# A two-layer graph network on one core: clearing only part of the message tables, degrees summed on GpSimd, beta and a factor of 16 folded elsewhere

### What is the reference?

```python
h = jnp.maximum(_layernorm(x), 0.0)
# layer 1
gate = silu(edge_attr @ W1.T + b1) @ W2.T + b2 + adapt_logit        # logit from a table of pairs of node types
msg = gate * h[dst] * (cw * node_mult[dst])[:, None]                # cw: a cosine of the distance
agg = segment_sum(msg, src) / clip(segment_sum(node_mult[dst], src), 1e-08)
x = x + (layernorm(h + agg) * gamma + beta)
# layer 2
h = jnp.maximum(_layernorm(x), 0.0)
deg = segment_sum(ones, dst with self-loops); dinv = rsqrt(deg); w = dinv[row] * dinv[col]
for _ in range(5):                                                  # K = 5, ALPHA = 0.8
    hk = 0.2 * segment_sum(w[:, None] * hk[row], col) + 0.8 * h
return x + hk
```

### What was edited?

Of each bucket only the places 384 to 607 are cleared, as one transfer for each table: 16 runs of 14 places (2800 bytes) in each of 50 buckets, read from 16 partitions of `zeros` that stand 8 apart, in place of five transfers that cleared the whole table from 128 partitions. Places below 384 are taken to be written by messages; a second condition (the emptiest bucket has 384 edges or more) joins the flag that picks the branch. Beta is added to x in the set-up block instead of to the layer's output in the node block. In the node block, ScalarE turns the fp8 row into floats and GpSimd sums it by halves; VectorE begins with the division of `agg` and comes to the largest count, the flag and `dinv` only before the second layer norm. In the propagation, the factor of 16 is multiplied into `dinv` (125 x 50) and not into `yn` (125 x 2400).

```diff
--- before.py
+++ after.py
@@ -31,6 +31,7 @@
 ACC_ROWS = 6400
 MW = H + 2
 CAP = 608
+LEAST = 384
 TAB_ROWS = LO * CAP
 NTAB = HT
 K = 5
@@ -156,7 +157,7 @@
             rest, logit_parts = ssb("rest", [NEL, 3, NEL]), ssb("logit_parts", [NEL, 3, GW], BF16)
             rows = ssb("rows", [TE, LO, H + 1])
             image = ssb("image", [P, LO, 3, GW], BF16)
-            bucket_sums, fullest = ssb("bucket_sums", [LO, HT]), ssb("fullest", [LO, 1])
+            bucket_sums, fullest = ssb("bucket_sums", [LO, HT]), ssb("fullest", [LO, 2])
             one_column = ssb("one_column", [TE, 2 * LO - 1], BF16)
             window_end_i = ssb("window_end_i", [1, NB], I32)
             window_f = ssb("window_f", [1, 2, NB])
@@ -208,9 +209,7 @@
             raw_ready, col_mm, col_copied, row_copied, angle, sined = (
                 sem("raw_ready"), sem("col_mm"), sem("col_copied"), sem("row_copied"), sem("angle"), sem("sined"))
             zeroed, bucket_ready, bucket_mm = sem("zeroed"), sem("bucket_ready"), sem("bucket_mm")
-            CLEARED = -(-TAB_ROWS // P)
-            zero_cols = ACC_ROWS // P * (H + 1)
-            zero_pieces = [(c, min(c + zero_cols, CLEARED * MW)) for c in range(0, CLEARED * MW, zero_cols)]
+            RUN = (CAP - LEAST) // 16 * MW
             ways = [(n, g) for n in (0, 2, 1) for g in range(BT // 4)]
             columns = {0: src_c, 1: dst_c, 2: wt_c[:, :]}
             WEIGHTS = 6
@@ -218,9 +217,9 @@
 
             def clear(eng, tables_of):
                 for table in tables_of:
-                    for c, end in zero_pieces:
-                        eng.dma_start(table[0:CLEARED * P, :].rearrange("(p r) f -> p (r f)", p=P)[:, c:end],
-                                      zeros[:, 0:end - c]).then_inc(zeroed, 16)
+                    eng.dma_start(table[0:TAB_ROWS, :].rearrange("(j r) f -> j (r f)", r=CAP)[:, LEAST * MW:CAP * MW]
+                                  .rearrange("j (c w) -> c j w", w=RUN),
+                                  zeros[0:P:P // 16, 0:RUN].unsqueeze(1).to_broadcast([16, LO, RUN])).then_inc(zeroed, 16)
             with nc.allow_non_contiguous_dma(reason="weights of a few KB, transposed once"), nc.Block() as block:
 
                 @block.sync
@@ -256,7 +255,7 @@
                     sp.wait_ge(first_out, 16)
                     sp.dma_start(first_row[:, :], first_edges.unsqueeze(0)).then_inc(tables, 16)
                     sp.wait_ge(tables, 16 * 11)
-                    sp.wait_ge(zeroed, 16 * HT * len(zero_pieces))
+                    sp.wait_ge(zeroed, 16 * HT)
 
                 @block.gpsimd
                 def _(p):
@@ -470,6 +469,9 @@
                     v.tensor_copy(rows[:, :, H:H + 1], mult[:, :].unsqueeze(2))
                     link(v.tensor_tensor(rows[:, :, 0:H], hn[:, :, :], mult[:, :].unsqueeze(2).to_broadcast([TE, LO, H]),
                                          ALU.mult))
+                    v.wait_ge(loaded_weights, 16 * WEIGHTS)
+                    link(v.tensor_tensor(xn[:, :, :], xn[:, :, :], beta_b[0:TE, :].unsqueeze(1)
+                                         .to_broadcast([TE, LO, H]), ALU.add))
                     v.wait_ge(tile_found, 16 * (QG + 1))
                     for c in range(QG + 1):
                         link(v.tensor_scalar(below[:, 0:TE], found[:, c, :], group_node[:, c:c + 1], 0.0, ALU.is_lt,
@@ -484,8 +486,11 @@
                     v.wait_ge(bucket_mm, LO)
                     link(v.tensor_reduce(bucket_sums[:, :], ps_q[0:LO, 0:T // 4].rearrange("p (h i) -> p i h", i=HT),
                                          AX.X, ALU.add))
-                    link(v.tensor_reduce(fullest[:, :], bucket_sums[:, :], AX.X, ALU.max))
-                    link(v.tensor_scalar(flags[0:LO, 3:4], fullest[:, :], float(CAP), None, ALU.is_gt))
+                    link(v.tensor_reduce(fullest[:, 0:1], bucket_sums[:, :], AX.X, ALU.max))
+                    link(v.tensor_reduce(fullest[:, 1:2], bucket_sums[:, :], AX.X, ALU.min))
+                    link(v.tensor_scalar(flags[0:LO, 3:4], fullest[:, 0:1], float(CAP), None, ALU.is_gt))
+                    link(v.tensor_scalar(fullest[:, 1:2], fullest[:, 1:2], float(LEAST), None, ALU.is_lt))
+                    link(v.tensor_tensor(flags[0:LO, 3:4], flags[0:LO, 3:4], fullest[:, 1:2], ALU.add))
                     v.sem_inc(flags_ready, 1)
                     v.wait_ge(flag_mm, 1)
                     link(v.tensor_reduce(flag_f[:, 0:1], ps_l[0:1, 256:260], AX.X, ALU.add))
@@ -542,6 +547,8 @@
             last_row = nodes.enter_context(nc.sbuf_tensor("last_row", [DP, NG // DP, LO, GN], F8))
             last_row_f = nodes.enter_context(nc.sbuf_tensor("last_row_f", [DP, NG // DP, LO, GN], F32))
             degree = nodes.enter_context(nc.sbuf_tensor("degree", [DP, NG // DP, GN], F32))
+            half_sums = nodes.enter_context(nc.sbuf_tensor("half_sums", [DP, NG // DP, LO // 2, GN], F32))
+            row_cast, summed = sem("row_cast"), sem("summed")
             degree_rows = nodes.enter_context(nc.sbuf_tensor("degree_rows", [LO, TE], F32))
             biggest = nodes.enter_context(nc.sbuf_tensor("biggest", [DP, 1], F32))
             ps_degree = nodes.enter_context(nc.psum_tensor("ps_degree", [P, 512], F32))
@@ -564,9 +571,27 @@
 
                 @block.scalar
                 def _(a):
+                    a.wait_ge(row_in, 16)
+                    a.activation(last_row_f[:, :, :, :].rearrange("p g j d -> p (g j d)"),
+                                 last_row[:, :, :, :].rearrange("p g j d -> p (g j d)"), ACT.Copy).then_inc(row_cast, 1)
                     root(a, 2)
                     root(a, 3)
                     root(a, 4)
+
+                @block.gpsimd
+                def _(p):
+                    def add(out, a, b, n):
+                        p.tensor_tensor(out, a, b, ALU.add).then_inc(summed, 1)
+                        p.wait_ge(summed, n)
+                    p.wait_ge(row_cast, 1)
+                    add(half_sums[:, :, :, :], last_row_f[:, :, 0:25, :], last_row_f[:, :, 25:50, :], 1)
+                    add(half_sums[:, :, 0:12, :], half_sums[:, :, 0:12, :], half_sums[:, :, 12:24, :], 2)
+                    add(half_sums[:, :, 0:6, :], half_sums[:, :, 0:6, :], half_sums[:, :, 6:12, :], 3)
+                    add(half_sums[:, :, 0:3, :], half_sums[:, :, 0:3, :], half_sums[:, :, 3:6, :], 4)
+                    add(half_sums[:, :, 0, :], half_sums[:, :, 0, :], half_sums[:, :, 1, :], 5)
+                    add(half_sums[:, :, 2, :], half_sums[:, :, 2, :], half_sums[:, :, 24, :], 6)
+                    p.tensor_tensor(degree[:, :, :], half_sums[:, :, 0, :], half_sums[:, :, 2, :], ALU.add
+                                    ).then_inc(degree_ready, 1)
 
                 @block.tensor
                 def _(t):
@@ -577,24 +602,6 @@
 
                 @block.vector
                 def _(v):
-                    v.wait_ge(row_in, 16)
-                    link(v.tensor_copy(last_row_f[:, :, :, :].rearrange("p g j d -> p (g j d)"),
-                                       last_row[:, :, :, :].rearrange("p g j d -> p (g j d)")))
-                    v.tensor_reduce(degree[:, :, :], last_row_f[:, :, :, :].rearrange("p g j d -> p g d j"), AX.X,
-                                    ALU.add).then_inc(degree_ready, 1)
-                    link(v.tensor_reduce(biggest[:, :], last_row_f[:, :, :, :].rearrange("p g j d -> p (g j d)"), AX.X,
-                                         ALU.max))
-                    link(v.tensor_scalar(flags[0:DP, 4:5], biggest[:, :], float(FINE), None, ALU.is_ge))
-                    v.sem_inc(flags_ready, 1)
-                    v.wait_ge(flag_mm, 1)
-                    link(v.tensor_reduce(flag_f[:, 1:2], ps_flag[0:1, 0:5], AX.X, ALU.add))
-                    link(v.tensor_copy(flag_i[:, 1:2], flag_f[:, 1:2]))
-                    v.wait_ge(degree_mm, 1)
-                    link(v.tensor_scalar(stat[:, 0, :], ps_degree[0:TE, 0:LO], 1.0, None, ALU.add))
-                    v.sem_inc(root_asked, 1)
-                    roots[0] += 1
-                    v.wait_ge(root_done, roots[0])
-                    link(v.reciprocal(dinv[:, :], stat[:, 1, :]))
                     link(v.tensor_scalar(stat[:, 0, :].unsqueeze(2), agg[:, :, H:H + 1], 1e-8, None, ALU.max))
                     link(v.reciprocal(stat[:, 1, :], stat[:, 0, :]))
                     link(v.tensor_tensor(work[:, :, :], agg[:, :, 0:H], bc(stat[:, 1, :]), ALU.mult))
@@ -602,9 +609,21 @@
                     layer_norm(v, hn[:, :, :], work[:, :, :], sq1[:, :, :])
                     link(v.tensor_tensor(work[:, :, :], work[:, :, :], gamma_b[0:TE, :].unsqueeze(1)
                                          .to_broadcast([TE, LO, H]), ALU.mult))
-                    link(v.tensor_tensor(work[:, :, :], work[:, :, :], beta_b[0:TE, :].unsqueeze(1)
-                                         .to_broadcast([TE, LO, H]), ALU.add))
```

(19 more changed lines are left out.)

### What does the profiler show before the change?

The page is one execution under the profiler, slowest core; times in us unless marked ns, Lnnn a source line. Parts: engine busy times, 40 slices in busy tenths (PEclk is TensorE's granted clock), DMA queues, the critical chain, the costliest instruction groups (busy, mean ns, idle before and its releaser), DMA issues. The chain is left out here.

```text
span 3439.3 us, 81603 instructions
## 1 busy us (share of the span) xinstructions
PE 2712.7 (79%) x18523; PEld 1854.2 (54%) x18523; DVE 2601.0 (76%) x9570; ACT 2079.8 (60%) x4987; POOL 1652.7 (48%) x1677
## 2 busy tenths in 40 slices
PE   2337888888787777788887788757775499999999
PEld 1225556665555555556665555546664266666666
DVE  6749999999999999999999999979998611111110
ACT  1038888888888888888888888867775000000000
POOL 4427777777777777777777777750000000000000
PEclk9769999999999999999999999975555699999999
DMA  9955544444444544544444444435453476666765
GB/s 289 413 154 119 119 117 120 121 117 122 116 122 117 121 119 116 123 116 121 119 120 120 117 122 115 114 97 143 143 147 92 188 281 246 275 252 245 283 249 198
DMA packets 364716, 552.64 MB, mean 161 GB/s; under 512 B 177474, under 2 KB 336371, under 8 KB 351600
## 3 DMA queue, kind: packets, MB, share of 16 engines
q1 hardware_dynamic: 266975, 442.64, 43.1%
q10 hardware_dynamic: 43797, 60.81, 5.1%
q0 software_dynamic: 53856, 48.03, 4.5%
HBM read 410.00 MB, written 141.24 MB: 160 GB/s over the span
## 5 line engine op out<-in xcount | busy, mean ns | idle before, releaser
L772 POOL DMA_INDIRECT msg_tab<-msg,target x1600 | 1566.0, 979 | 508.6 <-issue 376.3
L838 PE MATMUL ps_rows<-window,dst_t 128*128 128x168 bf16 x4800 | 459.4, 253 | 306.8 <-DVE msg L1090 304.5
L1818 PE MATMUL ps_prop<-chunk,y_parts 125*96 125x504 fp8e4 (+1 forms) x3000 | 622.4, 367 | 0.0
L942 ACT ACTIVATE gate<-ps_gate,adapt_cw,edge_cols 125x48 f32<-125x48 f32 x1600 | 517.1, 398 | 126.7 <-DVE adapt_cw L1126 105.5
L838 PEld LDWEIGHTS ps_rows<-window,dst_t 128*128 128x128 bf16 x4800 | 378.6, 105 | 362.8 <-DVE msg L1090 358.2
L1114 DVE TENSOR_SCALAR code_hot<-code_iota,code_in 128x400 bf16<-128x400 f16 x1800 | 517.5, 323 | 0.0
L1818 PEld LDWEIGHTS ps_prop<-chunk,y_parts 125*96 125x96 f16 x3000 | 361.2, 123 | 237.2
L1846 DVE TENSOR_TENSOR t<-ps_node,yn 125x192 f32<-125x192 f32 (+1 forms) x65 | 22.7, 350 | 586.8 <-PE ps_node L1796 586.8
L1120 DVE SCALAR_TENSOR_TENSOR junk_z<-free_idx,ztype,ps_rows 125x119 bf16<-125x119 f32 x1600 | 459.7, 334 | 0.2 <-DVE ztype L1102 0.2
L1830 ACT ACTIVATE sums_t<-ps_prop 96x500 f32<-96x500 f32 (+1 forms) x65 | 36.9, 567 | 697.6 <-PE ps_prop L1818 697.6
L868 PE MATMUL ps_count<-code_hot,hi_hot 128*128 128x400 bf16 x1800 | 411.1, 337 | 6.3 <-DVE code_hot L1114 4.5
(11 more groups left out here) (237 smaller groups left out, 4166.4 us busy)
## 6 DMA issues: line engine op xcount, KB each, us to landing
chunk<-counts SPq DMA_DIRECT2D x55, 3150.0 KB, 10.0
dst_keys<-dst_rows SPq DMA_DIRECT2D x200, 250.0 KB
hi_keys<-hi_rows SPq DMA_DIRECT2D x200, 244.1 KB
parts_in<-msg_tab SPq DMA_DIRECT2D x400, 118.8 KB, 2.5
counts<-slab ACTq DMA_DIRECT2D x200, 200.0 KB
attr<-in_edge_attr_dram SPq DMA_DIRECT2D x200, 156.2 KB
msg_tab<-zeros SPq DMA_DIRECT2D x24, 1225.0 KB, 29.9
msg_tab<-msg,target POOLq DMA_INDIRECT x1600
```

What stands on the lines that cost most here:

```text
L772: p.indirect_dma_start(msg_tab[i], bass.IndirectOffsetOnAxis(ap=target[:, par, i:i + 1], axis=0), msg[:, par, i, :], None).then_inc(scatte ...
L838: m = t.matmul(ps_row[:, g, GW * (i % RB):GW * (i % RB + 1)], dst_t[:, par, TE * i:TE * i + P], window[:, par, k, :], start=(k == 0), stop ...
L942: m = a.activation(gate[:, par, i, 0:H], ps_gate[0:TE, H * i:H * i + H], ACT.Identity, bias=adapt_cw[:, par, i:i + 1], scale=cw_c[:, bass. ...
L1818: m = t.matmul(ps[0:2 * H, n % BANKS, 0:w], y_parts[:, s % 2, j, :], source[:, :, j, :], start=(j == 0), stop=(j == LO - 1))
```

### How long did it take before?

| | before |
|---|---|
| median of 3 runs | 3437.58 us |
| the profiled execution, own time | 3441.1 us |
| its span | 3439.3 us |
| TensorE (matmul) busy | 2712.7 us, 79% |
| VectorE busy | 2601.0 us, 76% |
| ScalarE busy | 2079.8 us, 60% |
| GpSimd busy | 1652.7 us, 48% |
| DMA | 552.64 MB, HBM written 141.24 MB |
| mean granted TensorE clock | 0.899 |

### Did it help?

New time over old: 0.9878, so faster.

The changed kernel takes 3394.38 us (median of 4 runs, 3393.36 to 3399.52) beside 3438.65 us for the kernel before on the same chip: ratio 0.9878, 95% interval 0.9865 to 0.9891. The medians are 44.3 us apart, and the interval of the ratio allows 37 to 46 us; 3393 us had been forecast, with a range of 3382 to 3405. The profiled execution took 3399.52 us, 5 us above the median, and its span is 3397.7 us.

A forecast was written before the change was run, and what follows sets the result against it. Transfers were taken to limit the set-up block, with VectorE's chain and the node_parts stores next. Set-up 28 us, ScalarE's queue 2 and node block 14 summed to 44 us less: 3393 us, between 3382 and 3405.

The forecast's parts named there:

- Set-up: Set-up block: the next block begins near 182 us in place of 210.70, 28 us less, plus 2 from ScalarE's shorter queue.
- The two pieces of the term: Set-up: the split's first half is out near 155 us; then the stores of node_parts run alone for 21 us.
- The share of ScalarE's queue: Set-up: ScalarE issues two clears instead of ten ahead of its column copies; 0 to 5 us less, 2 taken.
- From the start of the stores to the next block: Set-up: 6.3 MB at 295 GB/s take 21 us, landing about 178 us; some 4 us later the next block begins.
- The clears themselves: Set-up: clears fall from 48.6 to 17.9 MB; 30.7 MB at 420 GB/s are 73 us of traffic, not all regained.
- strongest way to a slower kernel: Set-up: clears at 84 GB/s take 213 us, set-up ends near 250 us, kernel about 3463 us; slower given 0.02.
- Beta and the second bucket test: Set-up, VectorE's chain: they add some 3.3 us, hidden by the 5.97 us wait for gathered rows.
- Node block: Node block: VectorE starts 16.8 us sooner, 3.5 and 1.8 us come back later, beta add's 2.7 goes: 14.2 us less.
- the price of GpSimd's sums: Node block: GpSimd's sums run behind the first layer norm and should be ready in time; no cost was put on them.
- The factor of 16: Start of propagation: saves VectorE 1.2 us, but TensorE's start waits for the transfer of counts, so nothing comes of it.
- Edge blocks and propagation: Edge blocks and propagation: claimed to stay as they are, with no change in time.

### Why the forecast of 44 us held, and which of its terms did not

The main cause of the 44 us is that the stores of `node_parts` (6.3 MB of node rows, the last large transfers of the set-up block) no longer share the DMA engines with the clears of the message tables, and start sooner. Before, they were issued between 157.6 and 192.8 us, as one issue alone took 32.8 us while clears were still under way, and the next block began 53.1 us after the first of them. Now they are issued between 150.9 and 158.7 us, and the next block begins 30.8 us after the first. With the new clear put alone into the kernel before, the set-up ended at 181.20 us instead of 210.70 and the kernel took 3402.73 us instead of 3435.81, ratio 0.9913: about 30 us by the ratio, 33 by the medians.

The rest of the change, with the old clear put back, took 3424.18 us (ratio 0.9967): about 11 us. Its profile accounts for 7.5 of them, a node block shorter by 10.2 us and a set-up longer by 2.7. The interval of the ratio allows 7 to 15 us, so the rest is within the scatter.

That the total came out at 44 is in part luck. The profiles show 28.95 + 11.0 = 40 us in the set-up and the node block, where 30 and 14 had been forecast. The interval of the measured ratio, 0.9865 to 0.9891, allows 37 to 46 us, so 40 agrees with the measured time as well as 44 does.

**Set-up: 30 us less was forecast, 28.95 us measured.** The step that made this right was to take only the stretch behind the clears and not the bytes: 30.7 MB less at 420 GB/s would have been 73 us. The two pieces of the term were both off, in opposite ways, and that they nearly cancelled was luck.

- The stores were expected to start near 153 us (155, less 2 for ScalarE's shorter queue) and started at 150.93. The share of ScalarE's queue was mis-sized: fewer clears issued there gave some 5 us, not 2, as the column copies that begin VectorE's chain no longer waited for ten issues and a table load (the first of them began at 33.09 us instead of 41.16). A run in which ScalarE issued eight clears again, with the clears over by 141 us, had the stores and the end of the set-up 8 us later.
- From the start of the stores to the next block 27 us had been expected: 23 for the stores, from 295 GB/s in one slice, and 4 behind the last transfer. It took 30.8 us: the stores needed some 29, as they ran at 306, 268, 232 and 207 GB/s and then slower, and under 2 us followed, with no traffic from 180 us to the next block at 181.75.

**The clears themselves.** The forecast took them to vanish early, and put the rate at 420 GB/s. They went at 213 GB/s from 30 to 42 us where the old ones went at 420, and lasted until about 141 us, some ten before the stores began. The cause is the set of partitions that the zeros are read from: three times longer runs from the same 16 partitions, 8 apart, gave 209 GB/s, and half the run length from 32 partitions 4 apart gave 335. The Trainium skill, page "SBUF — State Buffer", section "Door 1: The DMA port swizzle", has the rate go by how many of SBUF's 16 DMA ports a set of partitions reaches, and the port by bits 2 to 4 and 6 of the partition number. By that rule, 16 partitions 8 apart reach eight ports, 32 partitions 4 apart all sixteen; an estimate from its 27.2 GB/s for a port is 218 GB/s for the first. The 213 and 209 GB/s agree; the 335 GB/s of the second are more than that but not the 436 that the page gives for all, and no run here tells whether the short runs are what is missing. Nor does a run here part the ports from the mere number of partitions, as the two sets differ in both. The forecast's strongest way to a slower kernel, clears at a fifth of the old rate (84 GB/s) that would have held the set-up to 250 us, did not come: it was half the rate. The lower rate cost nothing: with 32 partitions the clears ran out some 30 us sooner and the kernel took 3391.66 us, ratio 0.9878, as with 16.

**Beta and the second bucket test.** The forecast put 3.3 us into VectorE's chain and had them hidden by a wait of 5.97 us for gathered rows. That holds beside the new clear: the wait was 1.38 us with them and 4.60 without, and the stores began at 150.93 and 150.33 us. It does not hold beside the old clear: there the stores began 1.6 us later and the set-up ended 2.7 us later. The wait was no fixed slack, as its end depends on GpSimd: beside the beta add the issue of one gather took 2.38 us instead of 0.95. This accounts for 1.4 us; the rest of the 2.7 stays open.

**Node block: 14.2 us less was forecast, 11.0 measured (63.3 to 52.2 us).** Taking VectorE's start forward by 16.8 us was right. The term that failed is the price of GpSimd's sums, which the forecast put at nothing ("should be ready in time"): they were ready in time, but their price was on VectorE. GpSimd's adds lengthened two VectorE passes by 1.17 and 1.48 us, 2.65 in all; with the adds left out both passes were short again and the block took 49.6 us. The remaining half microsecond is in what comes back later, 5.8 us instead of 5.3. The same page of the Trainium skill, section "Who interferes with whom", says that VectorE shares one pair of SBUF ports with GpSimd, held for a whole instruction, so the later one waits. The trace agrees: GpSimd's first add ends at 2621.63 us and the held scaling, begun at 2620.33, at 2621.69; GpSimd's second add, begun together with a VectorE pass at 2621.72, took 4.32 us for 768 elements where the first took 3.56 for 1600, and the square begun at 2624.42 was longer by about the time to the end of that add at 2626.04.

**The factor of 16.** Nothing was expected from VectorE's shorter path, since TensorE waits for `counts`; it now starts 10.3 us after the load of `counts` is issued, and started 10.2 us after it before. Right.

**Edge blocks and propagation** were to stay as they are. The propagation did (733.7 and 734.0 us). The edge blocks and the collection took between 2420 and 2432 us in six profiles of kernels with the same code there, so the 2 us less in the profile of the changed kernel cannot be told from this scatter, and neither can the 4 us between the 44.3 us of the medians and the 40 of the two stages. Where in those blocks it arises stays open.

### What carries over to other kernels?

When traffic is cut, ask what waits behind it and until when; the gain is that stretch, not the bytes divided by the rate. Look also at what the issuing engine does next: ten transfers issued on ScalarE's queue held back the chain of the whole set-up by 5 us. Work moved to GpSimd beside VectorE is not free for VectorE, and a VectorE pass put beside GpSimd's gathers is not free for the gathers, even inside a wait.

### What did the hardware show that had not been expected?

- Stores of zeros from SBUF to DRAM went at 213 GB/s from 16 partitions 8 apart, at 335 GB/s from 32 partitions 4 apart and at 420 GB/s from 128 partitions, with the DMA engines busy all the time in each; from the 16 partitions the length of the runs (2800 or 8960 bytes) made no difference (213 and 209 GB/s).
- One issue of a store on ScalarE's queue took 32.8 us while clears filled the DMA engines, and 5.3 us with no clears under way, so the stores behind it went out that much later.
- GpSimd issued an indirect gather in 0.95 us, but in 2.4 to 3.2 us while VectorE ran passes with two inputs over 125 x 2400 floats such as the beta add; beside a sum of the same size along its rows it stayed at 0.95 us.
- A VectorE pass over 125 x 50 floats took 1.36 us instead of 0.19 beside a GpSimd add over 100 x 1600 floats.
